# Shared rounds for both experts of a pair, scatters from the first stage on, fp32 down products

## The edit

- A round's 128 slots hold the tokens of a pair's first expert and behind them those of its second; a pair takes ceil((c0 + c1) / 128) rounds instead of the larger of ceil(c0 / 64) and ceil(c1 / 64). There are at most 36 groups instead of 52. Silu's result is multiplied by a mask that compares each slot's place with the pair's boundary (m.bound).
- token_slots is cleared in 18 chunks at once, in place of 21 and, where a register asks for them, 5 more. slot_out is the same memory as token_slots, and its 6 clearing transfers of 1.5 MB are gone. Small inputs load on ACT's queue.
- 3 scatters are issued in route, 30 in prepare and 31 in the first recurrence step; each tile's first scatter waits for its own slots.
- The down product is one fp32 matmul on the loaded weights instead of three f16 ones; the down weights are no longer bounded and split. LAG is 2 instead of 3.
- Stores of the loop move from POOL's queue to SP's. The eight weights of each token are found by integer keys (expert number with the upper and the lower 15 bits of the weight, and the eight largest of them) instead of 64 compare-and-sum instructions.
- Blocks end without GpSimd's drain (no_gpsimd_drain=True), and PE waits for the halo copies by a semaphore.

```diff
-NGROUPS = (PAIRS + (TOKENS * TOP - 1) // HALF + GROUP - 1) // GROUP
+NGROUPS = (TOKENS * TOP + PAIRS * (P - 1)) // P // GROUP + 1
+NROUNDS = NGROUPS * GROUP
...
-LAG, NX = 3, 4
-AHEAD = LAG + NX - 1
...
 def scatter(nc, m, first, last):
 
     for k in range(first, last):
+        if k % TOP == 0:
+            nc.gpsimd.wait_ge(m.slots_done, k // TOP + 1)
...
             sp.wait_ge(S["zero_ready"], 1)
-            for n in range(8):
-                zero_slots(n, m.zeroed)
-
+            for n in range(ZCHUNKS):
+                zero_slots(n)
...
-            sp.wait_ge(S["total_done"], 1)
-            total = sp.value_load(m.total[0:1, 0:1], min_val=0, max_val=NGROUPS * GROUP)
-            with sp.If(total > GROUP * (ZGROUPS * ZFIRST - AHEAD)):
-                for n in range(ZFIRST, ZCHUNKS):
-                    zero_slots(n, m.more_zeroed)
...
+            pool.wait_ge(S["parts_lo"], NBLK)
+            pool.wait_ge(m.zeroed, 16 * ZCHUNKS)
+            scatter(nc, m, 0, IN_ROUTE)
...
+            for t, dram in ((m.bias_rows, m.dram.dt_bias), (m.a_log, m.dram.a_log), (m.carries, m.dram.carries)):
+                act.dma_start(t[:], dram).then_inc(m.decays_loaded, 16)
+            act.dma_start(m.shared[:, 0, 0:INTER], m.dram.w_gate_shared).then_inc(m.shared_loaded, 16)
+            act.dma_start(m.shared[0:INTER, 1, :], m.dram.w_down_shared).then_inc(m.shared_loaded, 16)
+            for t, dram in ((m.cw, m.dram.conv_w), (m.conv_b, m.dram.conv_b), (m.skip, m.dram.skip),
+                            (m.norm, m.dram.norm_w), (m.wo_stage, m.dram.w_out)):
...
-            link(V.tensor_scalar(count_i[:], counts_ps[:], float(HALF - 1), None, ALU.add))
-            link(V.tensor_scalar(count_i[:], count_i[:], HALF.bit_length() - 1, None, ALU.logical_shift_right))
-            both = count_i[:].rearrange("p (q c) -> p q c", c=2)
-            link(V.tensor_tensor(rounds[:], both[:, :, 0], both[:, :, 1], ALU.max))
+            link(V.tensor_copy(count[:], counts_ps[:]))
+            both = count[:].rearrange("p (q c) -> p q c", c=2)
+            link(V.scalar_tensor_tensor(rounds[:], both[:, :, 0], float(P - 1), both[:, :, 1], ALU.add, ALU.add))
+            link(V.tensor_scalar(rounds[:], rounds[:], P.bit_length() - 1, None, ALU.logical_shift_right))
...
+            V.tensor_scalar(base_code[:, :, 0], base[:], float(P), None, ALU.mult)
+            link(V.scalar_tensor_tensor(base_code[:, :, 1], base[:], float(P), both[:, :, 0], ALU.mult, ALU.add))
             codes = base_code[:].rearrange("p q c -> p (q c)").unsqueeze(1)
...
+                link(V.tensor_tensor(code[:, a:b, :], score_ps[g][:, 0:b - a, :], codes.broadcast_to([P, b - a, NE]), ALU.add))
+                link(V.tensor_tensor(code[:, a:b, :], code[:, a:b, :], mask[:, a:b, :], ALU.mult))
+                for j in range(a, b):
+                    last = V.max(code8[:, TOP * j:TOP * (j + 1)], code[:, j, :])
+                link(last)
+                V.tensor_copy(m.slot[:, TOP * a:TOP * b], code8[:, TOP * a:TOP * b]).then_inc(m.slots_done, b - a)
...
+            V.scalar_tensor_tensor(m.bound[:], table_ps[:, 2 * P:2 * P + NROUNDS], side[:, 0:1], round_no[:],
+                                   ALU.mult, ALU.subtract)
...
-def zero_results(nc, m, sp):
-
-    unsure = m.dram.slot_out[SURE * GS:, :].rearrange("(p r) d -> p (r d)", p=P)
-    width = unsure.shape[1] // OUT_CHUNKS
-    for n in range(OUT_CHUNKS):
-        sp.dma_start(unsure[:, width * n:width * (n + 1)].rearrange("p (n d) -> p n d", d=ZERO),
-                     m.zero[:].unsqueeze(1).broadcast_to([P, width // ZERO, ZERO])).then_inc(m.out_zeroed, 16)
...
-            scatter(nc, m, 0, m.scatter_cut)
+            scatter(nc, m, IN_ROUTE, IN_ROUTE + IN_PREPARE)
...
             def down(g):
-                pe.wait_ge(S["lo_done"], 2 * (g + 1))
+                pe.wait_ge(S["masked"], g + 1)
                 need(pe, S["y_copied"], g - 1)
                 for c, at in enumerate(offsets.pop(g)):
-                    out = y_ps[g % 2][:, P * c:P * (c + 1)]
-                    nc.tensor.matmul(out, h_hi[g % NH_BUF][:, c, :], weights(m.wd_hi, at), start=True, stop=False)
-                    nc.tensor.matmul(out, h_lo[g % NH_BUF][:, c, :], weights(m.wd_hi, at), start=False, stop=False)
-                    last = nc.tensor.matmul(out, h_hi[g % NH_BUF][:, c, :], weights(m.wd_lo, at), start=False, stop=True)
+                    last = nc.tensor.matmul(y_ps[g % 2][:, P * c:P * (c + 1)], hidden[g % NH_BUF][:, c, :],
+                                            weights(m.staged[1], at), start=True, stop=True)
                 last.then_inc(S["y_ready"], 1)
...
-            def high(g):
-                act.wait_ge(S["silu_done"], g + 1)
-
-                need(act, S["y_ready"], g - NH_BUF + 1)
-                if g < NH_BUF:
-                    act.wait_ge(S["zeroed"], 1)
-                for r, at in quarters:
-                    nc.scalar.activation(h_hi[g % NH_BUF][r, :, at], hidden[g % NHIDDEN][r, :, at], ACT.Copy,
-                                         scale=m.kappa[r, 0:1]).then_inc(S["hi_done"], 1)
-
             def step(g):
                 if g < NGROUPS:
                     act.wait_ge(S["up_ready"], g + 1)
-                    need(act, S["lo_done"], 2 * (g - NHIDDEN + 1))
-                    nc.scalar.activation(hidden[g % NHIDDEN][:].rearrange("p c t -> p (c t)"), up_ps[g % 2][:], ACT.Silu,
+                    need(act, S["y_ready"], g - NH_BUF + 1)
+                    nc.scalar.activation(hidden[g % NH_BUF][:].rearrange("p c t -> p (c t)"), up_ps[g % 2][:], ACT.Silu,
                                          scale=m.gate_back[:, 0:1]).then_inc(S["silu_done"], 1)
-                    high(g)
...
-            def weigh(k):
-
-                need(dve, S["hit_done"], k - HITS + 1)
-                nc.vector.scalar_tensor_tensor(hit[:, k % HITS, :], m.code[:, k // TOP, :], m.code8[:, k:k + 1],
-                                               m.picked[:, k // TOP, :], ALU.is_equal, ALU.mult,
-                                               accum_out=m.pick_w[:, k:k + 1]).then_inc(S["hit_done"], 1)
-
-            def low(g):
+            def mask(g):
                 if 0 <= g < NGROUPS:
-
-                    need(dve, S["y_ready"], g - NH_BUF + 1)
-                    for k, (r, at) in enumerate(quarters):
-                        dve.wait_ge(S["hi_done"], 2 * g + k + 1)
-                        nc.vector.scalar_tensor_tensor(h_lo[g % NH_BUF][r, :, at], hidden[g % NHIDDEN][r, :, at], m.kappa[r, 0:1],
-                                                       h_hi[g % NH_BUF][r, :, at], ALU.mult, ALU.subtract
-                                                       ).then_inc(S["lo_done"], 1)
+                    dve.wait_ge(S["silu_done"], g + 1)
+                    for c in range(GROUP):
+                        r, h = GROUP * g + c, hidden[g % NH_BUF][:, c, :]
+                        last = nc.vector.scalar_tensor_tensor(h, m.place[:], m.bound[:, r:r + 1], h, ALU.is_lt, ALU.mult)
+                    last.then_inc(S["masked"], 1)
 
             def step(g):
                 copy_turned(g + 1)
-                low(g - 1)
+                mask(g)
...
+            by_tile = m.pick_w[:].rearrange("p (j k) -> p j k", k=TOP)
+            half_tiles = [(0, TILES // 2), (TILES // 2, TILES)]
+            calls = [lambda: V.tensor_tensor(order, m.mask[:], m.expert_no[:].unsqueeze(1).broadcast_to([P, TILES, NE]), ALU.mult)]
+            for keys, op, by in ((key_hi, ALU.logical_shift_right, KEY_BITS), (key_lo, ALU.bitwise_and, (1 << KEY_BITS) - 1)):
+                calls.append(lambda op=op, by=by: V.tensor_scalar(key_bits, bits, by, None, op))
+                calls.append(lambda: V.tensor_tensor(key, order, key_bits, ALU.add))
+                for a, b in half_tiles:
+                    calls.append(lambda keys=keys, a=a, b=b: eight(keys, a, b))
+            calls.append(lambda: (V.tensor_copy(bits_hi[:], key_hi[:]), V.tensor_copy(bits_lo[:], key_lo[:]))[1])
+            calls.append(lambda: (V.tensor_scalar(bits_hi[:], bits_hi[:], (1 << KEY_BITS) - 1, KEY_BITS, ALU.bitwise_and,
+                                                  ALU.logical_shift_left),
+                                  V.tensor_scalar(bits_lo[:], bits_lo[:], (1 << KEY_BITS) - 1, None, ALU.bitwise_and))[1])
+            calls.append(lambda: V.tensor_tensor(m.pick_w[:].bitcast(I32), bits_hi[:], bits_lo[:], ALU.bitwise_or))
+            calls.append(lambda: V.tensor_tensor(by_tile, by_tile, m.wnorm[:].unsqueeze(2).broadcast_to([P, TILES, TOP]),
+                                                 ALU.mult))
+            for g, call in enumerate(calls):
+                work.setdefault(g, []).append(picked(call))
...
-    d.slot_out = nc.dram_tensor("slot_out", [NSLOTS, DM], F32, kind="Internal").ap()
+    d.slot_out = d.slots.bitcast(F32)
```

More of the change, by code:

```diff
@@ L56 @@
 FIRST_STEPS = 1
-LAG, NX = 3, 4
-AHEAD = LAG + NX - 1
+LAG, NX = 2, 4
 NCH = 4
```

(121 more changed lines are left out.)

138 lines of the change are left out of this document (47 added, 91 removed).

## The computation

```python
xn = layernorm(x)
probs = sigmoid(xn @ router_w.T + expert_bias)          # 1024 x 160 on each core
top_w, top_idx = top_k(probs, 8)
top_w = 2.5 * top_w / (sum(top_w) + 1e-9)
h1 = silu(einsum('th,eih->eti', xn, w_gate))            # 128 -> 64 for each expert
routed = einsum('eti,ehi->th', h1 * combine.T[:, :, None], w_down)   # 64 -> 128
shared = silu(xn @ w_gate_shared.T) @ w_down_shared.T
out = x + mamba2_both_ways(xn) * silu(routed + shared)
```

## Where the time went without the edit

| what | before |
|---|---|
| median of 3 runs | 402.21 us (401.44 to 417.6) |
| the profiled execution | 402.55 us |
| its span on the slowest core | 400.5 us |
| spans of the 8 cores | 394.3 to 400.5 us |
| busy share of the span: PE, DVE, ACT, POOL | 57%, 71%, 57%, 53% |
| DMA engines' share from 0 to 30, 30 to 60 and 60 to 90 us | 0.90, 0.96, 0.88 |
| scatters, gathers (issues on POOL) | 64 and 64 |

### One profiled run, no edit

How to read it: one execution, slowest core, us unless ns; L and a number is a source line. 1 busy time by engine, 2 the same in 40 slices (tenths; PEclk the granted TensorE clock), 3 DMA queues, 4 the chain that set the end, 5 groups by cost and what they waited for, 6 DMA issues and landing times. The chain is left out here.

```text
span 400.5 us, 6847 instructions; the slowest of 8 cores (394.3 to 400.5 us)
## 1 busy us (share of the span) xinstructions
PE 230.1 (57%) x1940; PEld 184.1 (46%) x1940; DVE 284.0 (71%) x742; ACT 227.0 (57%) x502; POOL 212.9 (53%) x328
## 2 busy tenths in 40 slices
PE   1641221400136782098999999993956766665860
PEld 0440000400025671087878787772845555554650
DVE  5696178561098895279999989853888777874855
ACT  1600145940185781058999999982666555555652
POOL 5210088888588888202222222223888888888511
PEclk9985565555555877579999999997798888869685
DMA  6998999961299911355667667652111111111103
GB/s 125 335 345 312 246 299 319 303 224 48 77 347 341 317 36 39 96 152 162 187 205 206 198 197 201 196 177 66 42 45 40 47 40 47 41 43 43 34 12 94
DMA packets 45850, 62.93 MB, mean 157 GB/s; under 512 B 5620, under 2 KB 30068, under 8 KB 44784
## 3 DMA queue, kind: packets, MB, share of 16 engines
q1 hardware_dynamic: 38912, 44.85, 36.8%
q0 software_dynamic: 6896, 17.57, 15.0%
HBM read 27.87 MB, written 34.54 MB: 156 GB/s over the span
## 5 line engine op out<-in xcount | busy, mean ns | idle before, releaser
L95 POOL DMA_INDIRECT token_slots<-x_parts,slot x64 | 70.6, 1103 | 46.0 <-issue 26.6
L103 POOL DMA_INDIRECT down_stage<-slot_out,slot x64 | 60.9, 952 | 21.5 <-issue 9.2
L1278 POOL DMA_DIRECT2D slot_out<-down_stage x35 | 26.4, 754 | 84.6 <-ACT down_stage L1374 81.6
L87 POOL MEMSET pause<- 128x256 bf16 x128 | 41.7, 325 | 0.1
L1359 ACT ACTIVATE down_stage<-down_stage,kappa 64x256 f16<-64x256 f32 x76 | 38.4, 505 | 2.2
L1366 ACT ACTIVATE down_stage<-ex_up_ps,gate_back 128x512 f32<-128x512 f32 x38 | 26.0, 685 | 23.5 <-PE ex_up_ps L1324 22.9
L1406 DVE SCALAR_TENSOR_TENSOR down_stage<-down_stage,kappa 64x256 f16<-64x256 f32 x74 | 35.3, 477 | 1.3
L1322 PE MATMUL ex_up_ps<-down_stage,wg 128*128 128x128 f16 x152 | 32.7, 228 | 5.6 <-issue 2.4
L1391 DVE COPY down_stage<-ex_xt_ps 128x1024 f16<-128x1024 f16 x39 | 26.8, 686 | 11.9 <-PE ex_xt_ps L1300 11.9
L1300 PE MATMUL ex_xt_ps<-ident,down_stage 128*128 128x128 f16 x312 | 25.0, 226 | 15.5 <-DMA down_stage<-token_slots 15.4
L1324 PE MATMUL ex_up_ps<-down_stage,wg 128*128 128x128 f16 x152 | 32.8, 228 | 0.0
(11 more groups left out here) (262 smaller groups left out, 740.9 us busy)
## 6 DMA issues: line engine op xcount, KB each, us to landing
token_slots<-zero SPq DMA_DIRECT2D x21, 512.0 KB, 6.5
down_stage<-token_slots SPq DMA_DIRECT2D x41, 256.0 KB, 3.4
slot_out<-zero SPq DMA_DIRECT2D x6, 1536.0 KB
slot_out<-down_stage POOLq DMA_DIRECT2D x35, 256.0 KB, 3.4
gate_stage<-in_w_gate_dram SPq DMA_DIRECT2D x4, 1280.0 KB, 17.9
down_stage<-in_w_down_dram SPq DMA_DIRECT2D x4, 1280.0 KB, 36.5
token_slots<-x_parts,slot POOLq DMA_INDIRECT x64
down_stage<-slot_out,slot POOLq DMA_INDIRECT x64
```

The costliest lines, as they stand in the source:

```text
L87: nc.gpsimd.memset(m.pause[:], 0.0).then_inc(m.rested, 1)
L95: nc.gpsimd.indirect_dma_start(out=m.dram.slots, out_offset=bass.IndirectOffsetOnAxis(ap=m.slot[:, k:k + 1], axis=0), in_=m.x_parts[:, k / ...
L103: nc.gpsimd.indirect_dma_start(out=m.fetched[:, k, :], out_offset=None, in_=m.dram.slot_out, in_offset=bass.IndirectOffsetOnAxis(ap=m.slot ...
```

## Forecast, written ahead of the run

The prediction took the scatters, the expert loop and the last recurrence stage with its gathers to set the end: 402 - 20 (loop) - 17 (scatters) - 3 (drains) = 362 us, stated as 363 us, range 348 to 383.

## Measured

Run time went down by 6.6%.

The changed kernel took 377.79 us (median of 4 runs, 373.76 to 379.67), the kernel before 403.99 us (median of 4, 401.44 to 417.6). The ratio is 0.934 with a 95% interval of 0.921 to 0.947: it is faster by 26 us. Medians are of all runs, while ratios and intervals leave out the runs that were over 1.5% above the fastest or in which one of the chip's two dies (four cores each) was slowed. The profiled execution took 379.67 us, 1.6% above the fastest; its core 0 has the longest span, and it is also the core with the most groups.

What follows compares the result with a forecast made beforehand.

Steps and rivals of the forecast that it cites:

- 20 us for the loop: Expert loop: 29 steps near 2.75 us, about 80 us, against 41 loads over 98.7 us before; a gain of 20 us.
- the count of 26 or 27 groups: Expert loop: 64 full rounds plus about half a round wasted for each of 80 expert pairs, some 104 rounds per core.
- the scatters wait for the clearing: Start of the scatters: 18 chunks instead of 21 and inputs on another queue should free them near 41 us, from 50.1.
- the 17 us for the scatters: Scatters ahead of the expert loop: earlier start lets the loop begin near 148 us instead of 165.65, a gain of 17 us.
- without the 9 MB of clearing none is slowed: First recurrence stage: with the 9 MB clearing of slot_out gone, no scatter is slowed; 64 take 100.5 us.
- 4 us for a change of blocks: Between the scatters and the expert loop: a block change of 4 us, added to 100.5 us of scatters.
- The equal step: Expert loop: masks and fp32 products offset the dropped splitting of hidden values, so a step stays near 2.75 us.
- The last stages were to stay: Behind the expert loop: the gathers and the last recurrence stage keep their time, no gain.
- 17 and 3 us were forecast ahead of the loop: Ahead of the loop: 17 us from earlier scatters, and perhaps 3 us from dropped drains at block ends.

## Afterwards

### Why the prediction held on the whole, and where it missed

The forecast was 363 us, with a range of 348 to 383 us. Measured were 377.8 us against 404.0 us before (ratio 0.934, 0.921 to 0.947). The direction was right and the time lies in the range, but the gain was 26 us where 40 were forecast.

**The main cause is the smaller number of groups.** Two experts of a pair now share their rounds, and a core has 27 to 29 groups instead of 34 or 35. With the old number of rounds put back alone, the kernel took 391.9 us, and on the mean of the cores the gathers behind the loop began 16.7 us later. (The time itself rose by 14 us: it goes by the slowest core, which has 29 groups and so gains only six.) The prediction had 20 us for the loop, from 29 steps of 2.75 us. The size of a step was right (2.7 to 2.8 us between stores), and the count of 26 or 27 groups was one low: cores have 27.6 on the mean, and the slowest has 29 and so 31 steps. The loop gave 17.0 us, 2.4 us for a group. The cheaper arithmetic gave next to nothing: with the old number of rounds the loop took 110.2 us, and 110.5 us in the kernel before.

**The second cause is the shorter clearing and the dropped drains.** With 21 chunks cleared instead of 18, the first scatter (the first indirect transfer of tokens to their slots), the first expert load and the end each came 4.0 to 4.5 us later. With the drains back, the end came 3.9 us later. With the rounds, the chunks and the drains all put back, the kernel took 405.9 us against 404.2 us for the kernel before (ratio 1.006), so that these three hold the whole net gain. That the scatters wait for the clearing was right, and so was their start: 41 us forecast, 40.5 us measured.

**The step that failed is the 17 us for the scatters, in its claim that without the 9 MB of clearing none is slowed.** The forecast took 64 scatters at 1.57 us and 4 us for a change of blocks from 41 us on, and set the loop's start at 148 us, though these terms add up to 145.5 us. It is at 154.4 us: from the first scatter to the first expert load 113.9 us were measured on the mean of the cores, where the terms give 104.5. From the first scatter to the end of the last, the kernel before takes 112.5 us and the changed one 112.6. Three things were missed:

- The slow scatters come from DVE and not from the clearing. With those 9 MB of clearing put back, the last scatter ended at 153.3 us against 153.2 without them. In the changed kernel an undisturbed scatter takes 0.96 us, and 1.15 to 2.26 us when it starts inside a 1.54 us splitting of gate weights by DVE (mostly 1.66 us). Half of these splittings, those of the down weights, are gone: what the 64 scatters take beyond 0.96 us each fell from 9.0 to 5.0 us, and did not fall to nothing.
- POOL stands at the end of the first block. After its three early scatters it waits until that block ends, and the block waits for loads whose source was stored behind the clearing: 4.2 us idle between the third and the fourth scatter on core 0, though the fourth one's slots and tokens are ready. The fourth scatter came 5.8 us earlier than before while the first came 9.8 us earlier, so 4.0 us of the early start were lost again. The sum of the scatters alone had no term for this, and the timeline of the kernel before already held 115.5 us from the first scatter to the first expert load (50.14 to 165.65 us) where the sum takes 104.5. No run took the early scatters out; what their three places are worth alone was not measured.
- POOL also waits 1.5 us more than usual after the 28th and again after the 56th scatter, on the mean of the cores. The kernel before has neither wait; their cause is open.

Together that leaves the length as it was: the slow scatters cost 4.0 us less than before and the second change of blocks 2.8 less (3.6 to 0.8 us), while the stall at the first block's end adds 4.0 and the two waits 3.0. The change of blocks and the way from the last scatter to the first expert load took 2.1 us, of the 4 that stood for a change of blocks.

DVE's splittings and one scatter on core 0 of the changed kernel (start us, length us, work):

```profile
109.37 1.54 DVE L466 SCALAR_TENSOR_TENSOR wg<-gate_stage,up,wg 128x1280 f16<-128x1280 f32 x1
...
110.09 1.66 POOL L98 DMA_INDIRECT token_slots<-x_parts,slot  x1 [0.28 <-POOL pause L88]
```

DVE split from 109.37 to 110.91 us, and the scatter that started at 110.09 us ended at 111.75 us, 0.84 us after the splitting. The other scatters on this core that started inside one of the last four splittings ended 0.84 to 0.85 us after it too. The Trainium skill, in "SBUF — State Buffer", section "SBUF: two separate sides", says that DVE and GpSimd share a port pair as an exclusive lock, which a DVE instruction with two inputs in SBUF takes only against a GpSimd instruction that reads SBUF, and that GpSimd cannot write the descriptors of its transfers while it is locked out. By that rule a scatter that starts inside a splitting ends about one normal length after the splitting, and the trace agrees: 0.84 us, where an undisturbed one takes 0.96 us. No run here took the gate weights' splittings away, so the lock itself is argued from this overlap and not shown by an experiment.

**The equal step was right for a reason only half seen.** The prediction said that the masks and the fp32 products would take what the splitting of hidden values gave back. PE stayed the fullest engine, 18.1 to 19.3 of 20 us on the eight cores from 190 to 230 us (the four fp32 products of a group take 1.15 us, the twelve f16 ones before took 1.0 to 1.1). But that does not make PE alone the limit: with one f16 product in the fp32 one's place, the gathers began only 0.5 us sooner on the mean of the cores, PE on core 3 was granted 0.79 to 0.95 of its clock where it had had 1.00 (between 190 and 230 us 0.89 to 1.00 on the eight cores, 1.00 on all of them before that edit), and it waited 5.8 us instead of 1.5 us for slot loads in 45 us. What sets the step stays open. In the Trainium skill, "FP8 and Floating Point Precision", section "TensorE Precision Notes", true fp32 takes four passes through the array. The traces show a smaller ratio for the whole group of products: 1.15 us for four fp32 products against 0.57 us for the four f16 ones that stood in their place, a factor of 2.

**The last stages were to stay, and grew by 2.0 us.** The 64 gathers (the transfers that fetch the results) took 100.8 us instead of 98.7; six of them, one in eight, came 1.88 us after the one before instead of 1.55. The cause is open.

The sum, on the mean of the cores: 17 and 3 us were forecast ahead of the loop and 11.7 measured there, 20 in the loop and 17.0 measured, 0 behind it and -2.0 measured. That makes 26.7 us in place of 40. It is partly luck that the time lies so well inside the range: nothing in the forecast stood for the stall at the first block's end, the slow scatters or the two waits, and the range was wide enough to hold them.

### What to carry to other kernels

Count the padding before the speed of a step: sharing a 128-row round between two experts took 7 of 35 groups, and that alone was worth 17 of 27 us on the mean of the cores, while the lighter arithmetic of the loop was worth 0.3 us at an equal number of groups. When a chain of equal transfers is priced, take its whole measured length (112 us) and not the count times the shortest interval (100 us), and ask for each slow one what another engine did in that moment. An early start of such a chain is lost in part where it must stand at a meeting of all engines: the first transfer came 9.8 us earlier here, and the fourth 5.8.

### What was not expected of the hardware

An engine made lighter can lose clock: with one f16 down product in place of the fp32 one, TensorE's granted clock in the loop fell from 1.00 to between 0.79 and 0.95 on core 3 (full speed being the 2.4 GHz level), and the loop did not become shorter there (93.2 against 91.4 us). The chip is not the cause, for the kernel with the rounds, the chunks and the drains put back, run on the same chip, was granted 1.00 from 190 to 230 us on seven of its cores. And 9 MB of writes beside the scatters cost them nothing, while a 1.54 us instruction of DVE lengthened the scatter that started inside it from 0.96 to 1.66 us.
